# One block for attention and token stage, with the token prologue inside attention's tail, late transposes grouped, and the first norm's transposes moved

**Profile.** The page is one execution under the profiler, slowest core; times in us unless marked ns, Lnnn a source line. Parts: engine busy times, 40 slices in busy tenths (PEclk is TensorE's granted clock), DMA queues, the critical chain, the costliest instruction groups (busy, mean ns, idle before and its releaser), DMA issues. The chain is left out here.

```text
span 1050.0 us, 25066 instructions
## 1 busy us (share of the span) xinstructions
PE 968.3 (92%) x6906; PEld 670.9 (64%) x6907; DVE 692.0 (66%) x1577; ACT 460.6 (44%) x1857; POOL 220.2 (21%) x309
## 2 busy tenths in 40 slices
PE   4899989999999999999999958999959999999990
PEld 2566567777777777777777724666646666666750
DVE  3583137888888888888888853666654644334775
ACT  1233135666666666666666632234432332222210
POOL 1001001111111111111111103236634562222220
PEclk9999889999999999999999968999969999999995
DMA  9621033444222222222222113666435574435978
GB/s 213 172 63 31 1 101 115 154 136 142 58 60 62 54 64 54 64 62 55 58 60 62 46 64 121 175 200 201 148 121 172 186 237 130 132 121 187 301 254 309
DMA packets 59931, 129.84 MB, mean 124 GB/s; under 512 B 12449, under 2 KB 23457, under 8 KB 59282
## 3 DMA queue, kind: packets, MB, share of 16 engines
q1 hardware_dynamic: 46706, 91.43, 30.8%
q0 software_dynamic: 12464, 36.64, 9.4%
q10 hardware_dynamic: 720, 1.31, 0.3%
HBM read 86.17 MB, written 45.01 MB: 125 GB/s over the span
## 5 line engine op out<-in xcount | busy, mean ns | idle before, releaser
L664 ACT ACTIVATE a_all<-s_all,m_neg 100x121 f32 (+1 forms) x624 | 237.4, 382 | 71.8 <-DVE m_neg L712 71.8
L541 PE MATMUL ps<-ctx_sb,shared 128*128 128x121 f32 x1248 | 170.0, 281 | 2.1 <-issue 2.1
L541 PEld LDWEIGHTS ps<-ctx_sb,shared 128*128 128x128 f32 x1248 | 154.7, 195 | 2.9 <-issue 2.7
L549 PE MATMUL ps<-shared,ctx_sb 128*121 128x512 f32 x312 | 145.5, 609 | 0.0
L701 DVE COPY aT<-ps 121x400 f32<-121x400 f32 x156 | 88.9, 570 | 51.1 <-PE ps L576 50.9
L664 ACT ACTIVATION_READ_ACCUMULATOR a_all<-s_all,m_neg (+1 forms) x624 | 116.7, 187 | 0.0
L1316 ACT ACTIVATE oT<-ps 128x512 f32<-128x512 f32 x57 | 34.0, 597 | 178.7 <-PE ps L1192 171.2
L1202 PE MATMUL ps<-w_sb,oT 128*128 x456 | 110.0, 385 | 0.8 <-ACT oT L1316 0.8
L1217 PE MATMUL ps<-w_sb,hT 128*128 x228 | 107.6, 594 | 2.0 <-DVE hT L1562 1.9
L576 PE MATMUL ps<-ident,a_all 100*121 100x100 f32 x624 | 101.8, 287 | 3.3 <-ACT a_all L664 3.3
L695 DVE TENSOR_TENSOR s_all<-ps,mask_add 100x484 f32 (+1 forms) x156 | 101.5, 652 | 0.3 <-PE ps L565 0.3
(11 more groups left out here) (229 smaller groups left out, 1280.7 us busy)
## 6 DMA issues: line engine op xcount, KB each, us to landing
ctx_sb<-ctx_tiles SPq DMA_DIRECT2D x78, 242.0 KB, 2.6
ctx_sb<-sent_dram SPq DMA_DIRECT2D x57, 257.0 KB, 2.8
a_in<-moe_dram SPq DMA_DIRECT2D x17, 512.0 KB, 5.3
w_sb<-w SPq DMA_DIRECT2D x16, 512.0 KB, 4.4
attn_dram<-o_norm POOLq DMA_DIRECT2D x39, 200.0 KB, 2.6
x_in<-x SPq DMA_DIRECT2D x8, 800.0 KB
a_in<-attn_dram SPq DMA_DIRECT2D x25, 256.0 KB, 3.9
x_res<-x SPq DMA_DIRECT2D x25, 256.0 KB, 2.8
```

Of the source, the lines that this page charges most:

```text
L541: last = pe.matmul(ps[:, KPS, c * KW:(c + 1) * KW], wk_sb[:, k, c * P:(c + 1) * P], keys_in[:, k, :], start=(k == 0), stop=(k == DC - 1))
L549: last = pe.matmul(ps[0:KW, VPS, :], vals_in[:, k, :], wv_sb[:, k, :], start=(k == 0), stop=(k == DC - 1))
L664: last = act.activation(a_all[:, k, :], s_all[:, i % 2, k, :], ACT.Exp, bias=m_neg[:, k:k + 1], accum_out=l_tile[:, i % 2, k:k + 1])
```

**Timings so far.**

| | before |
|---|---|
| median of 3 runs | 1051.94 us (1051.26 to 1052.28) |
| profiled execution | 1051.56 us, its span 1050.0 us |
| TensorE busy | 968.3 us (92%), mean granted clock 0.959 |
| VectorE busy | 692.0 us (66%) |
| ScalarE busy | 460.6 us (44%) |
| GpSimd busy | 220.2 us (21%) |

**Computes.**

```python
# B=32 batches, TQ=100 queries, TK=722 context rows, D=512, 16 heads, 8 experts, top 2
x = x + xattn(layernorm(x), ctx, ctx, mask)        # Q,K,V projections, softmax over 722, Wo
xt = layernorm(x).reshape(3200, 512)
gates = softmax(xt @ gate_w); topk_g, topk_i = top_k(gates, 2)
tok_w = topk_g.sum(-1)
h = gelu(einsum('nd,edh->enh', xt, w1) + b1)       # 256 hidden per expert
y = einsum('enh,ehd->end', h, w2) + b2
x = x + einsum('end,ne,n->nd', y, selected, tok_w)
```

**Patch.** The attention block's programs become a function `attention_stage()` on each engine, called at the head of the token block; the block between them is gone. In the loop the transposes of groups 2 and 3 stand together, then both key chunks, then the outputs 1 to 3; VectorE copies groups 2 and 3 one behind the other. In the tail, token work stands between attention's: three attention transposes and two projections (TensorE), two copies (ScalarE), three residual sums (GpSimd), and the loads for them. The first norm's transposes follow the projection of tile 2. Some buffers change address (a gap of 1632 elements a partition), and semaphore `s_sc` of the token stage is renamed. The diff is shown without changes of indentation and renames.

```diff
 # sync
-sp.wait_ge(s_od, 16 * n2 + 16)
+sp.wait_ge(s_od, 16 * n2)
 for t in range(NB):
     sp.dma_start(a_in[:, t, :], attn_tiles[t]).then_inc(s_ai[t], 16)
+sp.wait_ge(s_sc, n2 + 2)
+sp.wait_ge(s_sm, n2 + 2)
+for t in range(NB):
+    sp.dma_start(x_res[:, t, :], x_tiles[t]).then_inc(s_xr[t], 16)
...
 def load_attention(t):
     if t < NT:
+        if t == STORED:                  # STORED = (B - 3) * TQ // P
+            sp.wait_ge(s_all_od, 1)
...
-for t in range(NB):
-    load_residual(t)
 load_attention(NB)
 # gpsimd
 store(n2)
+pool.wait_ge(s_w["bo"], 16)
+for t in range(3):
+    residual(0, t)
 store(n2 + 1)
-pool.wait_ge(s_od, 16 * n2 + 48)
...
-residual(0, 0)
-residual(0, 1)
-residual(0, 2)
+attention_stage()
...
-for t in range(3, 11):
+flat_residual(3)
+pool.wait_ge(s_od, 16 * pool.value_load(count[0:1, 1:2], min_val=B - 2, max_val=PAIRS - 2) + 48)
+pool.sem_inc(s_all_od, 1)
+for t in range(4, 11):
     flat_residual(t)
 # tensor
 with pe.Fori(0, n2) as i:
     pe.wait_ge(s_sm, i + 1)
     scores(i + 1)
     pe.wait_ge(s_ctx, 16 * i + 48)
-    for r in range(4):
-        transposes(i, r)
-        last = keys(r)
-        if r == 3:
-            last.then_inc(s_kps, 1)
-        if r:
-            outputs(i, r - 1)
-    outputs(i, 3)
+    transposes(i, 0)
+    keys(0)
+    transposes(i, 1)
+    keys(1)
+    outputs(i, 0)
+    transposes(i, 2)
+    transposes(i, 3)
+    keys(2)
+    keys(3).then_inc(s_kps, 1)
+    outputs(i, 1)
+    outputs(i, 2)
+    outputs(i, 3)
     values(i + 1)
     transposes_back(i)
 pe.wait_ge(s_sm, n2 + 1)
 scores(n2 + 1)
+pe.wait_ge(s_w["wo"], 16)
+pe.wait_ge(s_w["gate"], 16)
 for r in range(4):
     transposes(n2, r)
     if r:
         outputs(n2, r - 1)
 outputs(n2, 3)
 values(n2 + 1)
-transposes(n2 + 1, 0)
-transposes(n2 + 1, 1)
+pe.wait_ge(s_sm, n2 + 2)
+transpose_attention(0)
 transposes_back(n2)
+transposes(n2 + 1, 0)
+transpose_attention(1)
+project(0)
+transposes(n2 + 1, 1)
 outputs(n2 + 1, 0)
 outputs(n2 + 1, 1)
 transposes(n2 + 1, 2)
 transposes(n2 + 1, 3)
 outputs(n2 + 1, 2)
 outputs(n2 + 1, 3)
+transpose_attention(2)
+project(1)
 transposes_back(n2 + 1)
...
-transpose_attention(0)
-transpose_attention(1)
-project(0)
-transpose_attention(2)
-project(1)
-transpose_norm(0)
+attention_stage()
 for t in range(NT):
     transpose_attention(t + 3)
     project(t + 2)
+    if t == 0:
+        transpose_norm(0)
     gate(t)
     transpose_norm(t + 1)
 # scalar
-exponentials(n2 + 1, last_tile=True)   # copy_outputs(n2) stood ahead of its third group
+copy_outputs(n2)
+attention(0)
+exponentials(n2 + 1)
+attention(1)
 copy_outputs(n2 + 1)
...
 act.activation(warm3[:, 1:2], warm3[:, 0:1], ACT.Sqrt)
-attention(0)
-attention(1)
 deviation(0)
 # vector
-for r in range(4):
-    weights(i, r)
-    if ahead > 0:
-        last = masked(i + 1, r)
-        if r == 3:
-            last.then_inc(s_sm, 1)
+for first in (0, 1, 2):
+    weights(i, first)
+    if first == 2:
+        weights(i, 3)
+    if ahead > 0:
+        masked(i + 1, first)
+if ahead > 0:
+    masked(i + 1, 3).then_inc(s_sm, 1)
```

More of the change, by code:

```diff
@@ L36 @@
 U = 3
+GAP = 1632
+STORED = (B - 3) * TQ // P
 DUMMY = 2 * N
@@ L502, in _ @@
[L502 to L533, removed]
-                pool.wait_ge(s_od, 16 * n2 + 48)
-                pool.sem_inc(s_held, 1)
@@ L537, in _ @@
[L537 to L556, removed]
-                    last.then_inc(s_kps, 1)
[L559 to L562, removed]
-                        for r in range(4):
[L564 to L588, removed]
-                    if r == 3:
-                        last.then_inc(s_ops, 1)
-                def transposes_back(i):
-                    pe.wait_ge(s_oc, i + 1)
-                    for r in range(4):
-                        last = pe.transpose(ps[0:TQ, OPS, r * P:(r + 1) * P], oT_sb[:, r, :], ident[:, :])
-                    last.then_inc(s_av, 1)
-                n2 = pe.value_load(count[0:1, 1:2], min_val=B - 2, max_val=PAIRS - 2)
-                pe.wait_ge(s_w["wk"], 16)
-                pe.wait_ge(s_w["wv"], 16)
-                pe.sem_inc(s_v, 1)
-                pe.sem_inc(s_on, 1)
-                all_keys(0)
-                values(0)
-                scores(0)
-                all_keys(1)
-                with pe.Fori(0, n2) as i:
-                    pe.wait_ge(s_sm, i + 1)
-                    scores(i + 1)
-                    pe.wait_ge(s_ctx, 16 * i + 48)
-                    for r in range(4):
-                        transposes(i, r)
-                        last = keys(r)
-                        if r == 3:
-                            last.then_inc(s_kps, 1)
-                        if r:
-                            outputs(i, r - 1)
-                    outputs(i, 3)
-                    values(i + 1)
-                    transposes_back(i)
-                pe.wait_ge(s_sm, n2 + 1)
-                scores(n2 + 1)
[L624 to L627, removed]
-                outputs(n2, 3)
-                values(n2 + 1)
-                transposes(n2 + 1, 0)
-                transposes(n2 + 1, 1)
-                transposes_back(n2)
-                outputs(n2 + 1, 0)
-                outputs(n2 + 1, 1)
-                transposes(n2 + 1, 2)
-                transposes(n2 + 1, 3)
-                outputs(n2 + 1, 2)
-                outputs(n2 + 1, 3)
-                transposes_back(n2 + 1)
@@ L788, in cross_attention_and_routed_ffn @@
+        x_res = sb("x_res", [P, NB, D])
+        oT = sb("oT", [P, DC, P])
+        stats3 = sb("stats3", [P, 6])
+        mv3 = sb("mv3", [P, 2])
+        std3 = sb("std3", [P, 1])
+        rstd3 = sb("rstd3", [P, NT])
+        shift3 = sb("shift3", [P, NT])
+        warm3 = sb("warm3", [1, 2])
+        hn = sb("hn", [P, NH, D])
+        hT = sb("hT", [P, DC, P])
         b1_sb = sb("b1_sb", [P, E, CAP])
@@ L892, in cross_attention_and_routed_ffn @@
         s_ag = sem("normalised_again")
-        s_sc = [sem(f"rows_scattered_{j}") for j in range(NH)]
+        s_rs = [sem(f"rows_scattered_{j}") for j in range(NH)]
         s_z = sem("zeros_ready")
@@ L940, in _, with attention_stage, pair, refill_keys @@
             def _(sp):
+                def attention_stage():
+                    n2 = sp.value_load(count[0:1, 1:2], min_val=B - 2, max_val=PAIRS - 2)
+                    def pair(i):
+                        return sp.value_load(pair_list[0:1, bass.ds(i, 1)], min_val=0, max_val=PAIRS - 1)
+                    def refill_keys(i, nxt):
+                        sp.wait_ge(s_kps, i)
+                        sp.sem_inc(s_held, 1)
+                        sp.dma_start(keys_in[:, :, :], ctx_tiles[nxt]).then_inc(s_ctx, 16)
+                    def refill_values(i, nxt):
+                        sp.wait_ge(s_vps, i)
+                        sp.sem_inc(s_held, 1)
+                        sp.dma_start(vals_in[:, :, :], ctx_tiles[nxt]).then_inc(s_ctv, 16)
+                    def refill_mask(i, nxt):
+                        sp.wait_ge(s_madd, i)
+                        sp.sem_inc(s_held, 1)
+                        sp.dma_start(mask_in[:, :], mask_tiles[nxt]).then_inc(s_msk, 16)
+                    def refill(i):
+                        nxt = pair(i + 1)
+                        far = pair(i + 2)
+                        refill_keys(i + 2, far)
+                        refill_values(i + 1, nxt)
+                        refill_mask(i + 2, far)
+                    one = pair(1)
+                    refill_keys(1, one)
+                    refill_mask(1, one)
+                    refill(0)
+                    sp.dma_start(wo_sb[:, :, :], wo).then_inc(s_w["wo"], 16)
+                    sp.dma_start(bo_sb[:, :], bo.partition_broadcast(P)).then_inc(s_w["bo"], 16)
+                    sp.dma_start(gate_sb[:, :, :], gate_w).then_inc(s_w["gate"], 16)
+                    with sp.Fori(1, E + 1) as i:
+                        refill(i)
+                        sp.dma_start(w1_sb[:, bass.ds(i - 1, 1), :], w1[:, bass.ds(i - 1, 1), :]).then_inc(s_w["w1"], 16)
+                        sp.dma_start(w2_sb[:, bass.ds(i - 1, 1), :], w2[:, bass.ds(i - 1, 1), :]).then_inc(s_w["w2"], 16)
+                    with sp.Fori(E + 1, n2) as i:
+                        refill(i)
+                    refill_values(n2 + 1, pair(n2 + 1))
+                    sp.wait_ge(s_od, 16 * n2)
+                    sp.sem_inc(s_held, 1)
+                    for t in range(NB):
+                        sp.dma_start(a_in[:, t, :], attn_tiles[t]).then_inc(s_ai[t], 16)
+                    sp.wait_ge(s_sc, n2 + 2)
+                    sp.wait_ge(s_sm, n2 + 2)
+                    sp.sem_inc(s_held, 1)
+                    for t in range(NB):
+                        sp.dma_start(x_res[:, t, :], x_tiles[t]).then_inc(s_xr[t], 16)
+                    sp.wait_ge(s_ctx, 16 * n2 + 32)
+                    sp.wait_ge(s_ctv, 16 * n2 + 32)
+                    sp.wait_ge(s_msk, 16 * n2 + 32)
+                    sp.sem_inc(s_held, 1)
```

(218 more changed lines are left out.)

239 lines of the change are left out of this document (47 added, 192 removed).

**Effect.** The edit saved 1.7% of the run time.

The kernel after takes 1034.18 us (median of 4 runs, 1031.73 to 1036.72), beside 1051.6 us of the kernel before in the same comparison. The ratio is 0.9834, 95% interval 0.9807 to 0.9861: 17.4 us less, where 25 us were forecast. The profiled execution took 1035.44 us, its span is 1033.9 us.

A forecast was written before the change was run, and what follows sets the result against it. TensorE, never idle for long, was taken to set the loop pass, with VectorE and ScalarE limiting the gain; waits left it idle at the boundary. 1051.94 - 9 - 16 = about 1027 us, range 1018 to 1036.

The forecast's parts named there:

- 9 us of the attention loop: Attention loop, 37 passes: grouped transposes, keys and outputs cut a pass from 12.02 to 11.77 us, saving 9 us.
- 16 us of the boundary: Attention to token stage: three attention transposes and two projections fill TensorE's 14 us of idle time, saving an estimated 16 us.
- first gate at about 633 us: End of the boundary: the first gate, at 649.40 us before, was put at about 633 us by the 16 us saved.
- The feared wait for the exponentials: Attention loop, strongest way to end slower: grouped transposes wait 0.4 us every pass, +6 us; with boundary losses about 1057 us.
- The rest runs as before: After the boundary: the token stage and the experts were claimed to run as before, with no term in the sum.

**Why the prediction was right in its direction and two thirds of its size.**

The forecast was 1027 us with a range of 1018 to 1036 us, as 1051.94 less 9 us of the attention loop and 16 us of the boundary. 1034.18 us lies in the range, near its slow end; the gain was 17.4 us, not 25. The forecast's "first gate at about 633 us" is 649.40 less 16 and leaves out the 9 us that the loop gives ahead of it; its own terms put the gate at 624 us. It came at 630.30 us.

**Main cause.** Two separate gains. TensorE's regrouping in the attention loop shortens 37 passes from 12.02 to 11.74 us: with the regrouping alone, on the kernel before, the kernel took 1043.1 us beside 1050.56 us, and 36 passes took 422.97 us beside 432.82 us. One block for attention and token stage, with the first projections inside attention's tail, brings the first gate 10.7 us closer to the value projection of the last loop pass, most of it by the end of the block that is gone: with that alone (the loop's old order kept) the kernel took 1044.56 us beside 1050.56 us. Against these 21 us, 5 us were lost in other stretches of the profiled executions.

**The loop, forecast 9 us: right, 10.3 us in the traces.** The forecast put the pass at 11.77 us; it is 11.74. It read that TensorE is never idle for long in a pass, so that fewer turns between transposes, keys and outputs shorten it. The same work takes 3.50 us where it took 3.81: 0.15 us less on the outputs, 0.10 on the keys, 0.06 on the transposes. Outputs use the array in another shape (121*32) than transposes (100*121) and keys (128*128), and a pass has one change less into that shape and out of it. That the grouping is the cause is shown by the runs; what a change does inside TensorE is not. The Trainium skill, TensorEngine Tiling (Array Packing), section Tiling Modes (Key Properties), says that changing the tiling mode drains TensorE; the 0.15 us that the weight load waits for behind each set of outputs, once less a pass, agrees. The forecast left open whether VectorE's new order had a part: with TensorE's grouping kept and VectorE's order put back the kernel took 1032.98 us, with passes of 11.74 us. It has none.

**The feared wait for the exponentials: not there.** The grouped transposes could have waited 0.4 us a pass for ScalarE. In the steady pass the last exponential ends at 408.07 us, and the eight transposes of both groups run through from 407.76 to 408.71 us with no idle time between them, because the exponentials now start at 401.99 us in a pass whose values start at 399.54 us (2.45 us later), where it was 406.27 and 403.33 us (2.94 us later). The forecast said that the maxima would come earlier and pull them forward, and they do.

**The boundary, forecast 16 us: mis-sized, 10.7 us.** The forecast expected the last exponentials about 2 us later for the copy ahead of them, and a first gate behind VectorE's norm. Both are there: the last exponentials start 16.35 us behind the last pass's values, where it was 14.30. What it missed is that projection 2 (the third, as they count from 0) too was put behind that chain. ScalarE's third copy of attention stands, as before, behind a one-element square root (which waits for a value that VectorE writes) and the first deviation, and these come only after attention's last output is normalised. ScalarE's and VectorE's timeline of the kernel after:

```profile
613.53 0.51 ACT L1141 ACTIVATE oT_sb<-ps 128x400 f32<-128x400 f32 x1 [2.95 <-PE ps L925]
...
618.03 0.69 DVE L1358 TENSOR_TENSOR o_run<-o_run,ps 100x512 f32<-100x512 f32 x1 [3.52 <-PE ps L934]
618.86 0.69 DVE L1361 TENSOR_TENSOR o_norm<-o_run,l_inv 100x512 f32<-100x512 f32 x1
...
619.82 0.20 ACT L1213 ACTIVATE warm<-warm 1x1 f32<-1x1 f32 x1 [4.48 <-DVE warm L1537]
...
621.78 0.29 ACT L1195 ACTIVATE std<-mv,eps_sb 128x1 f32<-128x1 f32 x1 [1.76 <-DVEq L1392]
...
621.98 0.58 ACT L1182 ACTIVATE oT<-ps 128x512 f32<-128x512 f32 x1
```

TensorE idles 4.78 us for the last line, and projection 2 then takes 5.59 us and not 3.60, since the granted clock is down behind the wait (0.70 from 624 to 630 us). That is 6.8 us. With the copy alone moved ahead, the wait is 0.40 us, the first gate comes 5.9 us sooner behind the last loop pass, 16.6 us sooner than before the change, and the kernel took 1030.48 us; at the second gate 2.5 us of it are left, as the second norm is then waited for. So this order accounts for the 5 us that the first gate is short of the forecast. Of the whole time it costs less: 2.5 us at the second gate, and 3.7 us between the medians or 2.3 us by the ratios, whose intervals overlap.

The chain that ends in this copy is itself late, by the change's own order. ScalarE copies attention's last outputs from 613.53 to 614.04 us, but TensorE first does the second projection (613.89 to 617.32 us) and only then transposes these outputs back; VectorE waits 3.52 us for them, and its normalised output comes 31.5 us behind the last pass's values, where it was 27.9. The chain that ended last runs through all of this. With the second projection behind the transposes back, the norm could start about 3 us sooner, an estimate from these lines; no run tries it.

**What fills the hole.** The forecast credited the boundary's gain to work that fills TensorE's waits, the block's end among them. With one block but the tail's order of before, the stretch from the last loop pass to the first gate is 46.89 us, where it was 53.63 us before and is 42.96 us after. About 7 us come from the block's end being gone (TensorE had been idle for 9.6 us there), together with the loads and GpSimd's residual sums that were moved ahead, and 3 to 4 us from the interleaving; in the median of the whole kernel (1035.43 us) the interleaving is not clear of noise. Moving the first norm's transposes is worth nothing that was measured: with them put back in their place the kernel took 1032.08 us, and that stretch 43.10 us.

**"The rest runs as before": wrong by 5 us in the profiled executions.** The start took 2.0 us longer, the part after the last gate 2.6 us. The instructions there are the same but for the first pass's regrouping; what differs is the granted clock. Busy times by window of the kernel before, then of the kernel after, in the first pass:

```profile
158.00:162.00 4.00, 4.00 (x41) 3.23 (x40) 1.64 (x4) 0.00 (x0) 0.00 (x0) 0.85 0.00 0
```

```profile
158.00:162.00 4.00, 4.00 (x25) 3.50 (x25) 1.61 (x4) 0.36 (x4) 0.00 (x0) 0.50 0.00 0
162.00:166.00 4.00, 4.00 (x41) 3.19 (x41) 3.93 (x9) 1.52 (x5) 1.04 (x2) 0.83 0.13 34
```

TensorE is busy all 4 us in both, but gets 25 matmuls done at half clock where it did 41. In the first expert tiles the kernel after stays at 0.50 and 0.63 from 764 to 772 us, where the kernel before had 0.77 and 1.00 from 782 to 790 us, at the same work; there, 2.1 of the 2.6 us have come about by the third expert tile's transposes (18.96 us behind the last gate, where it was 16.84). The Trainium skill, TensorE: Matmul & The Clock Gate, section What's actually happening, has a clock of two levels that is low unless activity releases it, and that rises at a point which varies from run to run; the trace agrees, in that both low stretches follow waits of TensorE (1.27 and 1.85 us in the first pass, 5.69 us ahead of the first expert tile), and in the first pass the clock rose later in one of two executions of the same instructions. For the start this is no effect of the change: a kernel that differs from the one after only behind the loop, in the tail's order, had its first values at 161.80 us, 3.0 us sooner and sooner than the kernel before. For the 2.6 us at the end nothing was isolated. From the last gate on the six kernels with one block took 279.5 to 282.6 us in their profiled executions, the two with separate blocks 279.1 and 279.3. The order of work there is the same in all eight, so a spread of 3 us is there without any edit; whether a part of the 2.6 us belongs to the merged block stays open.

**What to carry to other kernels.**

Where one engine is never idle in a loop, look at how often it changes between shapes of work: one change less in a 12 us pass gave 0.28 us, 37 times, without touching any other engine. When a stage boundary is merged, follow each engine's own order across it: one small copy that stands behind the last result of the old stage holds the new stage's large work, and new work put ahead of the old stage's last step delays all that waits for that step. And compare stretches cut at the same work, not whole times, when the clock alone moves the whole time by several us.

**What was not expected of the hardware.**

The time up to the values of the first pass varied from 161.80 to 164.80 us over the eight kernels profiled: 162.79, 164.80, 162.14, 163.58, 161.80, 164.20, 162.31 and 163.51. Up to the loop their program is the same, and the first pass differs only in the loop's order; kernels with the same loop span the whole 3 us. The same kernel's runs follow the clock: the kernel after had spans of 1030.2 and 1031.3 us at a mean granted clock of 0.967, and 1033.9 and 1035.1 us at 0.962. The profile shown here is one of the slower two, so part of the 5 us that "the rest runs as before" is short in this pair of traces may not be in the medians.
